# Moving side work of the attention steps by one or two heads, and one load per unit at the end

## The diff under test

In steps with a next batch (`LATE[m]` is 1) the following moves by slots: the last values of the batch before (0 to 1) with their copy out, `zn` on VectorE (0 to 1), the two context tiles (2 and 4 to 3 and 5), the transpose of the context (6 to 7), the output projection `y` with its statistics (8 to 10, the aggregation 9 to 11, the normalisation on ScalarE 11 to 12, the statistics of `x2` 13 to 14), the values of group 1 (8 and 9 to 9 and 10), the transpose of `h` (9 to 10), the router's logits and the top two (11 to 12), the first half of group 2 (12 to 13). The first half of group 0 moves ahead (7 to 6). On GpSimd `y_rstd` now stands ahead of `spread_v`. At the end each unit is read back by one transfer in place of two, and the first unit's two results are added on VectorE, so that TensorE adds one operand in place of two there.

```diff
--- before.py
+++ after.py
@@ -37,6 +37,7 @@
 EXPERTS = 8
 TOP = 2
 LAG = 2
+LATE = {True: 1, False: 0}
 RING = 10
 FULL = (13, 8)
 STACKS = 3
@@ -255,7 +256,7 @@
         s_ya = [sem(f"results_in_{i}") for i in range(5)]
         s_o2, s_ost, s_omv, s_ove, s_or, s_on, s_x3 = (sem("ffn_out"), sem("ffn_stats"), sem("ffn_mean_var"),
                                                             sem("ffn_var_eps"), sem("ffn_rstd"), sem("ffn_normed"), [sem("x3_of_gpsimd"), sem("x3_of_vector")])
-        s_cen = sem("last_unit_centered")
+        s_cen, s_both = sem("last_unit_centered"), sem("first_unit_both_choices")
         s_onb, s_out = sem("ffn_bias"), sem("out_written")
 
         block = ctx.enter_context(nc.Block())
@@ -445,8 +446,7 @@
             out_v = out.rearrange("b (p t) d -> p b (t d)", t=QT)
 
             for u in range(len(UNITS)):
-                for c in range(TOP):
-                    sp.dma_start(ya[:, c, unit(u), :], ys_v[:, c, unit(u), :]).then_inc(s_ya[u], 16)
+                sp.dma_start(ya[:, :, unit(u), :], ys_v[:, :, unit(u), :]).then_inc(s_ya[u], 16)
             def store(first, last, of_pool, of_vector):
                 wait(sp, s_x3[0], of_pool)
                 wait(sp, s_x3[1], of_vector)
@@ -641,14 +641,14 @@
                             keep_busy(ps_exp[0])
                     if e:
                         exp_scores(n, h)
-                    if h == 0 and c:
+                    if h == LATE[m] and c:
                         pv(C, 3, 0)
                         pv(C, 3, 1)
                     if h == 2 and d:
                         if not m:
                             wait(pe, s_pl, D_)
                         zn_T(D_)
-                    if h == 2 and c:
+                    if h == 2 + LATE[m] and c:
                         wait(pe, s_yn, 2 * C)
                         wait(pe, s_u, 2 * C + 2)
                         if C == 0:
@@ -658,24 +658,25 @@
                         shift_T(n, 1)
                     if h == 4 and d:
                         two_tiles(D_, ps_d, s_znT, D_ + 1, znT, attn_w_sb[:, :], P, s_aw_ps)
-                    if h == 4 and c:
+                    if h == 4 + LATE[m] and c:
                         wait(pe, s_ctx, 2 * C + 1)
                         ctx_tile(C, 1)
-                    if h == 6 and c:
-                        ctx_T(C)
-                    if h == 7 and e:
+                    if h == 7 - LATE[m] and e:
                         if n == 0:
                             pe.wait_ge(s_rest, NB)
                         pv(n, 0, 0)
+                    if h == 6 + LATE[m] and c:
+                        ctx_T(C)
+                    if h == 7 and e:
                         pv(n, 0, 1)
-                    if h == 8 and c:
+                    if h == 8 + 2 * LATE[m] and c:
                         two_tiles(C, ps_c, s_ctxT, C + 1, ctxT, wo_sb[:, :], P, s_y_ps)
-                    if h == 8 and e:
+                    if h == 8 + LATE[m] and e:
                         pv(n, 1, 0)
-                    if h == 9 and d:
+                    if h == 9 + LATE[m] and e:
+                        pv(n, 1, 1)
+                    if h == 9 + LATE[m] and d:
                         h_T(D_)
-                    if h == 9 and e:
-                        pv(n, 1, 1)
                     if h == (10 if n < 0 else 11) and m:
                         shift_T(M, 0)
                     if n < 0 and h == 3:
@@ -688,9 +689,9 @@
                         pe.wait_ge(s_smax, NB * HEADS)
                     if n == NB - 1 and 3 <= h < HEADS - 1:
                         keep_busy(ps_max[1])
-                    if h == 11 and d:
+                    if h == 11 + LATE[m] and d:
                         two_tiles(D_, ps_d, s_tT, D_ + 1, tT, gate_w_sb[:, :], EXPERTS, s_lg_ps)
-                    if h == 12 and e:
+                    if h == 12 + LATE[m] and e:
                         pv(n, 2, 0)
                     if h == 14 and e:
                         pv(n, 2, 1)
@@ -836,9 +837,12 @@
             for _ in range(3):
                 nc.tensor.matmul(ps_pv[:, :], ident, h_sb[:, 0:4, :].rearrange("p t d -> p (t d)"), start=True, stop=True)
             for u in range(len(UNITS)):
-                pe.wait_ge(s_ya[u], 32)
-                add_up(u, ya[:, 0], False, False)
-                add_up(u, ya[:, 1], False, True).then_inc(s_o2, 1)
+                if u == 0:
+                    pe.wait_ge(s_both, 1)
+                else:
+                    pe.wait_ge(s_ya[u], 16)
+                    add_up(u, ya[:, 1], False, False)
+                add_up(u, ya[:, 0], False, True).then_inc(s_o2, 1)
 
 
         @block.scalar
@@ -935,16 +939,16 @@
                         shift_high(n, 1)
                     if h == 3 and e:
                         shift_out(n, 1)
-                    if h == 7 and c:
+                    if h == 7 + LATE[m] and c:
                         ctx_T(C)
                     if h == 8 and d:
                         h_normed(D_)
-                    if h == 9 and d:
-                        affine(D_, s_tT_ps, tT[:, :], s_tT, 2)
-                    if h == 9 and e:
-                        pv_out(n, 0)
                     if h == 9 and m:
                         shift_high(M, 0)
+                    if h == 9 + LATE[m] and e:
+                        pv_out(n, 0)
+                    if h == 9 + LATE[m] and d:
+                        affine(D_, s_tT_ps, tT[:, :], s_tT, 2)
                     if h == (10 if n < 0 else 11) and m:
                         shift_out(M, 0)
                     if n < 0 and h == 3:
@@ -954,7 +958,7 @@
                         last_middle_part()
                     if n < 0 and h == 15:
                         act.wait_ge(s_wvo, 16 * 4)
-                    if h == 11 and c:
+                    if h == 11 + LATE[m] and c:
                         y_normed(C)
                     if h == 15 and d:
                         gap_exp(D_)
@@ -1276,34 +1280,34 @@
                     turn = max_turn(n, m, e, h)
                     if turn:
                         take_max(*turn)
-                    if h == 0 and d:
+                    if h == LATE[m] and d:
                         zn_of(D_)
                     if h == 2 and e:
                         shift_low(n, 1)
-                    if h == 2 and c:
+                    if h == 2 + LATE[m] and c:
                         ctx_tile(C, 0)
                     if h == 4 and d:
                         h_out(D_)
-                    if h == 4 and c:
+                    if h == 4 + LATE[m] and c:
                         ctx_tile(C, 1)
                     if h == 5 and d:
                         wait(dve, s_h, 2 * D_ + 2)
                         stats(lambda t: h_sb[:, D_ * QT + t, :], h_st, s_hst)
                         mean_var(D_, h_st, h_mv, s_hst, s_hmv)
-                    if h == 8 and c:
+                    if h == 8 + 2 * LATE[m] and c:
                         wait(dve, s_y_ps, C + 1)
                         stats(lambda t: ps_c[:, t * P:t * P + P], y_st, s_yst)
                     if h == (9 if n < 0 else 10) and m:
                         shift_low(M, 0)
                     if n < 0 and h == 5:
                         rest_of(NB - 1)
-                    if h == 9 and c:
+                    if h == 9 + 2 * LATE[m] and c:
                         mean_var(C, y_st, y_mv, s_yst, s_ymv)
-                    if h == 11 and d:
+                    if h == 11 + LATE[m] and d:
                         top_two(D_)
                     if h == 13 and d:
                         one_hots(D_)
-                    if h == 13 and c:
+                    if h == 13 + LATE[m] and c:
                         wait(dve, s_x2, C + 1)
                         stats(lambda t: x2_sb[:, C * QT + t, :], z_st, s_zst)
                         mean_var(C, z_st, z_mv, s_zst, s_zmv)
@@ -1472,6 +1476,8 @@
                     nc.vector.scalar_tensor_tensor(x3[:, first + t, :], on[:, first + t, :], o_r[:, first + t:first + t + 1],
                                                    x2_sb[:, first + t, :], ALU.mult, ALU.add).then_inc(s_x3[1], 1)
 
+            dve.wait_ge(s_ya[0], 16)
+            nc.vector.tensor_tensor(ya[:, 0, unit(0), :], ya[:, 0, unit(0), :], ya[:, 1, unit(0), :], ALU.add).then_inc(s_both, 1)
             ffn_stats(0)
             ffn_stats(1)
             ffn_stats(2)
@@ -1625,10 +1631,10 @@
                     h_rstd(D_)
                 if d and D_ > 0:
                     scatter(D_ - 1, 2, 4)
+                if c:
+                    y_rstd(C)
                 if c and n + 1 < NB:
                     spread_v(n + 1)
-                if c:
-                    y_rstd(C)
                 if d:
                     copy_rows(D_)
                 if c:
```

## The computation

```python
def _L0_attn_ref(x):
    q, k, v = heads(x @ w_q.T), heads(x @ w_k.T), heads(x @ w_v.T)
    attn = softmax(einsum('bhqd,bhkd->bhqk', q, k) / sqrt(D))
    return merge(einsum('bhqk,bhkd->bhqd', attn, v)) @ w_o.T

def _L0_ffn_ref(x):
    h = x + layer_norm(x, ln1_g, ln1_b) @ attn_w.T
    t = layer_norm(h, ln2_g, ln2_b)
    top_vals, top_idx = top_k(t @ gate_w.T, 2)
    rw = softmax(top_vals)
    out = sum over the two chosen experts e of rw_e * ((silu(t @ gate_proj[e].T) * (t @ up_proj[e].T)) @ down_proj[e].T)
    return h + out

x = x + layernorm(attention(layernorm(x)))
x = x + layernorm(ffn(layernorm(x)))
```

## Where the time went without the edit

| | before |
|---|---|
| median of 3 runs | 325.3 us (321.65 to 326.16) |
| the profiled execution, its own time | 325.18 us |
| its span in the profile | 323.4 us |
| PE busy | 284.9 us (88%) |
| DVE busy | 229.7 us (71%) |
| ACT busy | 167.5 us (52%) |
| POOL busy | 173.9 us (54%) |
| mean granted TensorE clock | 0.981 |

### Profiler output for the unedited kernel

The page is one execution under the profiler, slowest core; times in us unless marked ns, Lnnn a source line. Parts: engine busy times, 40 slices in busy tenths (PEclk is TensorE's granted clock), DMA queues, the critical chain, the costliest instruction groups (busy, mean ns, idle before and its releaser), DMA issues.

```text
span 323.4 us, 7750 instructions
## 1 busy us (share of the span) xinstructions
PE 284.9 (88%) x2446; PEld 219.1 (68%) x2446; DVE 229.7 (71%) x671; ACT 167.5 (52%) x365; POOL 173.9 (54%) x307
## 2 busy tenths in 40 slices
PE   0789899999899999999997999989999999998760
PEld 0566645555565646465665998889989999996330
DVE  6668877888898989897854867777746555552073
ACT  2545177787777777877785353342332333330041
POOL 4377500133658676767677688765632444444062
PEclk9979999999999999999997999999999999999996
DMA  6044423483736461611332211122231111000622
GB/s 213 27 143 140 143 63 100 134 246 105 235 109 211 144 205 51 192 60 39 98 116 68 61 34 43 43 69 68 91 87 43 44 43 27 26 25 10 191 101 97
DMA packets 24710, 31.90 MB, mean 99 GB/s; under 512 B 3727, under 2 KB 19218, under 8 KB 23808
## 3 DMA queue, kind: packets, MB, share of 16 engines
q1 hardware_dynamic: 22336, 27.08, 28.4%
q0 software_dynamic: 2336, 4.34, 4.1%
HBM read 22.21 MB, written 9.52 MB: 98 GB/s over the span
## 4 chain that ended last, share of the span: by engine, by line
PE 57%; DVE 25%; DMA 5%; issue 4%; POOL 4%; ACT 2%; SPq 1%; DVEq 0%; POOLq 0%
PE ps L603 21%; DVE neg_max L1089 12%; PE ps L617 11%; PE ps L535 7%; PE ps L508 5%; PE ps L488 3%; PE ps L521 3%; PE ps L557 2%; DMA stacks<-routed_results 2%; DMA stacks<-shiftT 1%; PE ps L594 1%; DVE ctx_sb L1103 1%; PE ps L830 1%; DVE h_sb L1111 1%; DMA routed_rows<-rows,slot 1%
## 5 line engine op out<-in xcount | busy, mean ns | idle before, releaser
L1089 DVE TENSOR_REDUCE neg_max<-ps 128x2 f32<-128x512 f32 x128 | 83.9, 684 | 14.6 <-PE ps L508 13.8
L883 ACT ACTIVATE probs<-ps 128x512 f32<-128x512 f32 x128 | 73.5, 596 | 28.1 <-PE ps L521 26.9
L603 PE MATMUL ps<-rT,w_now 128*128 128x128 f32 x624 | 80.7, 278 | 0.6 <-issue 0.6
L603 PEld LDWEIGHTS ps<-rT,w_now 128*128 128x128 f32 x624 | 76.2, 194 | 1.0 <-DVE w_now L1256 0.8
L1657 POOL DMA_INDIRECT routed_results<-early,rows_in x39 | 44.7, 1146 | 46.8 <-DVE early L1249 41.3
L976 ACT ACTIVATE silu<-ps 128x512 f32<-128x512 f32 x39 | 23.3, 598 | 58.3 <-PE ps L603 58.3
L508 PE MATMUL ps<-stacks 72*128 72x256 bf16 x256 | 49.5, 275 | 3.3 <-DVE neg_max L1089 2.5
L521 PE MATMUL ps<-stacks 74*128 74x256 bf16 x256 | 48.9, 272 | 2.0 <-ACT probs L883 1.2
L617 PE MATMUL ps<-down_sb,hidT 128*128 x312 | 42.1, 278 | 3.7 <-DVE hidT L1237 1.5
L617 PEld LDWEIGHTS ps<-down_sb,hidT 128*128 128x128 f32 x312 | 37.9, 192 | 5.4 <-issue 5.3
L1592 POOL DMA_INDIRECT routed_rows<-rows,slot x32 | 33.1, 1033 | 13.6 <-issue 12.9
(11 more groups left out here) (165 smaller groups left out, 408.0 us busy)
## 6 DMA issues: line engine op xcount, KB each, us to landing
stacks<-qk_parts SPq DMA_DIRECT2D x36, 192.0 KB
gate_up_sb<-gate_up_dram SPq DMA_DIRECT2D x8, 512.0 KB, 3.9
qk_parts<-gate_up_sb SPq DMA_DIRECT2D x16, 192.0 KB, 2.7
rows_in<-routed_rows SPq DMA_DIRECT2D x39, 66.0 KB, 1.9
stacks<-qk_parts SPq DMA_DIRECT2D x24, 96.0 KB
down_sb<-down_dram SPq DMA_DIRECT2D x8, 256.0 KB, 4.5
stacks<-routed_results SPq DMA_DIRECT2D x6, 256.0 KB, 5.1
x_sb<-x_dram SPq DMA_DIRECT2D x3, 256.0 KB, 4.9
```

The costliest lines, as they stand in the source:

```text
L603: last = nc.tensor.matmul(bank_[p][:, k * P:k * P + P], w_now[:, p, half * INTER + k * P:half * INTER + k * P + P], rT[:, p, :], start=Tru ...
L883: nc.scalar.activation(probs[:, h % 8, :, :].rearrange("p t s -> p (t s)"), ps_exp[h % 2][:, :], ACT.Exp, scale=SCALE).then_inc(s_exp, 1)
L1089: nc.vector.tensor_reduce(neg_max[:, b % 2, :, h:h + 1], ps_max[h % 2][:, :].rearrange("p (t k) -> p t k", t=QT), AX.X, ALU.max, negate=Tr ...
```

## Forecast, written ahead of the run

TensorE and VectorE were taken to hold the attention steps' pace in turns. 325.3 - 4.2 (steps) + 0.3 (last step) - 0.4 (end) = 321.0 us, range 316.8 to 324.8 us.

## Timing with the edit

Run time went up by 1.8%.

| | before | changed |
|---|---|---|
| median, first comparison | 324.38 us (4 runs, 321.65 to 326.16) | 330.19 us (4 runs, 327.21 to 336.49) |
| ratio of changed to before | | 1.0184 (95%: 1.0105 to 1.0262) |
| the profiled execution, its own time | 325.18 us | 331.88 us |
| its span | 323.4 us | 330.1 us |
| mean granted TensorE clock in the span | 0.981 | 0.956 |

What follows compares the result with a forecast made beforehand.

Steps and rivals of the forecast that it cites:

- What bounds the step: Attention steps: TensorE and VectorE take turns holding the pace; in heads 6 to 11 VectorE idles 1.61 us, TensorE is busy.
- what spreading the side work can win: Attention steps, heads 6 to 11: at most VectorE's idle time, 1.61 us per step; a little under half counted on.
- 0.7 us for each step: Six attention steps with both a next and an earlier batch: 0.7 us saved in each, 4.2 us in all.
- the way to the other side: Normalisation of y: ScalarE waits on GpSimd, exponentials held back 0.8 us in six steps, about 326 us; no separate chance.
- The end: Reading back the second unit: half as many issues bring its transfer's landing forward by perhaps 0.4 us.
- The last step: Step into the last batch: zn keeps its slot while statistics ahead of it are later, giving back some 0.3 us.

## Afterwards

### Why the prediction was wrong

The forecast was 321.0 us, made of 0.7 us won in each of six attention steps, 0.3 given back in the last and 0.4 won at the end. The kernel took 330.2 us, and 328.8 when measured again. The main cause of the measured outcome: TensorE's clock stood at half inside the attention steps, for 10.2 and 3.4 us in the profile of the changed kernel, which is 5.7 of the 6.3 us by which its steps were longer. That no gain stood against this loss has another cause: the late aggregation of y's statistics took the whole gain of a step (17.37 us, where it was 17.21; with the aggregation one slot earlier and nothing else changed it is 16.59).

- **What bounds the step, and what spreading the side work can win: right.** In the middle of the step VectorE's idle time fell from 1.61 to 1.00 us and TensorE had no gap. With the aggregation of y moved from slot 11 to slot 10, a step takes 0.62 us less than before, near the 0.7 that was forecast. The 0.7 was set at a little under half of VectorE's idle time and rested on no row of its own, so how near it came is in part luck.
- **The step that failed: 0.7 us for each step, although y's chain had one slot less.** The prediction named this chain as the way to the other side (the normalisation of y gets one slot behind its aggregation, where it had two) and then left it out of the sum. Behind the aggregation stand GpSimd's rstd, ScalarE's normalisation, GpSimd's `x2` and VectorE's statistics of `x2`. In the trace of before GpSimd ended the rstd 13.4 us after the first exponential of the step and the statistics of `x2` began at 15.1 us; after the change it is 14.3 and 16.2 us. VectorE waited for `x2` for 5.7 us in six steps, where the kernel before shows no such wait, and ScalarE for the rstd for 5.4 us instead of 3.4. Moving the aggregation by two slots and what rests on it by one leaves one slot less between them; the diff shows this, and the sum had to charge it. With this slot given back the step was 0.78 us shorter, so the term left out was as large as the gain that was forecast. It showed mostly on VectorE, not on the exponentials as the prediction had it for this case.
- **What the prediction did not have at all: the clock.** It took the durations of a kernel with a mean clock of 0.981 over as they were. In the changed kernel TensorE waits two or three times close together at the end of each step (0.19, 0.45 and 0.34 us within 2.1 us in an undisturbed one; in the kernel before four waits of 0.11 to 0.30 us are spread over 11 us of the step). In both profiles of the changed kernel the clock went from 2.4 to 1.2 GHz at most 1.2 us behind such a wait: for 10.2 and 3.4 us in one, for 3.4 us in the other. The same step took 21.79 us with the 10.2 us of half clock and 17.26 us without, 4.5 us less; 3.4 us cost 1.5 us. Over eight runs the mean clock was 0.974 or lower, against a median of 0.984 and 0.978 for the kernel before. The new end seems to have a part in this: with the end alone changed the median is 0.977 and the time is not measurably longer; in its profile 8.3 us of half clock lie at the very end, where TensorE executes nothing. Span times mean clock, a rough measure of the work at full clock, is 316.8 us for the changed kernel and 316.4 for the kernel before beside it: by this the change is worth nothing either way without the clock.
- **What lets the clock fall is shown in part.** With six extra matmuls put into slots 14 and 15, where TensorE waited, the steps stayed at 17.37 us, no half clock fell inside them in the profile, and the kernel took 325.6 us, 1.0048 of the time before where the changed kernel took 1.0184 and 1.0154. With the same matmuls added to the kernel with the earlier aggregation the median clock was 0.980, where it was 0.968 without them. Even so, two of the ten runs with the matmuls added to the changed kernel had a clock below 0.95. But the waits alone do not decide it. Three waits of 0.57, 0.37 and 0.32 us were followed by no fall in the second profile of the changed kernel, where almost the same three stood around the fall to 10.2 us of half clock in the first; most steps of either profile end in such waits and keep the clock; and the steps of before lost it too, once, for 6.8 us. The Trainium skill, "TensorE: Matmul & The Clock Gate", section "A second HAM failure mode: psum-queue depth-cycling", tells of a kernel whose clock swings because TensorE idles shortly and often between groups of matmuls. The falls in these traces, with waits of 0.3 to 0.6 us ahead of them, agree with that; the steps with the same waits and a full clock show that it doesn't happen each time.
- **The end: right in size and of no weight.** From the last expert store's landing to the second unit's matmuls it took 6.72 us, where it took 7.28, a gain of 0.56 us where 0.4 was forecast. Fewer issues brought the transfer's start forward by 0.88 us, and the larger transfer took 0.31 us longer. With the end alone changed, the kernel took 324.67 us against 323.73, ratio 1.0018 (0.9969 to 1.0066): not to be seen in the time.
- **The last step: too small to judge.** 0.3 us was charged for it; from the start of the last step to the end the profile has 168.3 against 168.0 us, after the end had won its half microsecond.

Moving y's aggregation earlier mends the steps but not the time: 323.76 against 323.73 us, at a median clock of 0.968. In its one profile no half clock lies inside the steps; beside those at the very start and end there is one, of 3.4 us at 293.5 us. TensorE was idle for 3.8 us in its steps, less than the 5.7 us of the kernel before. Where the other runs lost the clock isn't recorded, so why a kernel with shorter steps gets a lower clock stays open.

Undoing the moves of the batch before (context, y and `x2`) while the others stay made the steps 17.82 us long. GpSimd's scatters then stood ahead of y's rstd until 1.5 us after the aggregation was done. They came 0.85 us later than in the kernel before, as did the statistics of `h` that GpSimd's rstd of `h` waits for, behind a `zn` that was still one slot late. The moves hang together over GpSimd's order of work.

### What to carry to other kernels

When side work is moved by slots in a software pipeline, list every producer and consumer of the moved chain across all engines and compare the slots between them before and after: here one pair that was one slot closer cost 0.78 us in each step, all that the rest had won. The same list holds for an engine that works its queue in order: here a `zn` one slot later on VectorE set back all that stands behind it on GpSimd, by 0.85 us. And where TensorE holds the pace, look at its short waits as well as at its busy share: in this kernel the clock fell behind some of the places where several of them stood close together, though not behind all, and the loss was then larger (4.5 us) than the waits themselves (1.3 us). A mean clock does not say by itself what it cost: read from the trace whether TensorE had work in the half-clock time.

### What the runs showed of the hardware

- Half-clock stretches inside the steps lasted 3.4, 6.8 and 10.2 us. An undisturbed step of 17.36 us became 18.90 us with 3.4 us of them, and one of 17.26 us became 21.79 us with 10.2 us.
- Half clock at the very end, for 5.8 us in the kernel before and 8.3 us with the end alone changed, cost no matmul any time, since TensorE executed none there.
- 1.3 us of extra matmuls per step (six, at 0.22 us each) cost nothing in the changed kernel, because they lay in waits, and 0.64 us once the waits were gone.
- The end with one load per unit can lose its gain to the clock: in the second profile of the changed kernel the clock was at half from 308.6 us, and the eight matmul rows on the chain (L831) took 5.41 us, where they take 3.71 at full clock.
